# Products of 128 outputs written as two products of 64 in a recommender tower

## What was changed

A new function `by_halves` writes one product of 128 outputs as two of 64: the first 64 columns of the weights to output partitions 0 to 63, the other 64 to partitions 64 to 127, both with the same moving columns. `spread_to`, `spread_first` and the first two dense layers call it. The number of columns, the order of the work and all waits stay.

```diff
+            def by_halves(dst, w, cols, start=True, stop=True):
+                for half in range(2):
+                    last = pe.matmul(dst[half * K:(half + 1) * K, :], w[:, half * K:(half + 1) * K], cols,
+                                     start=start, stop=stop)
+                return last
+
             def spread_to(dst, j, p):
                 for n in range(2):
                     cols = slice(p * PAIR + n * GRP, p * PAIR + (n + 1) * GRP)
-                    last = pe.matmul(dst[:, n * GRP:(n + 1) * GRP], spread_sb[:, j, :], parts_t[:, cols],
-                                     start=True, stop=True)
+                    last = by_halves(dst[:, n * GRP:(n + 1) * GRP], spread_sb[:, j, :], parts_t[:, cols])
                 return last
...
-                pe.matmul(made, select[:, t, :], parts_t[:, half * GRP:(half + 1) * GRP], start=True, stop=True)\
+                by_halves(made, select[:, t, :], parts_t[:, half * GRP:(half + 1) * GRP])\
                     .then_inc(x0b_spread_a if by_act else x0b_spread_v, 1)
...
                 for half, (w, rows_used) in enumerate(((wt1_a, P), (wt1_b, K + D))):
-                    last = pe.matmul(mlp_ps(i, n, 1), w[0:rows_used, n * P:(n + 1) * P],
-                                     features[0:rows_used, half, lo:hi], start=half == 0, stop=half == 1)
+                    last = by_halves(mlp_ps(i, n, 1), w[0:rows_used, n * P:(n + 1) * P],
+                                     features[0:rows_used, half, lo:hi], half == 0, half == 1)
...
                 for n in range(H2 // P):
-                    last = pe.matmul(mlp_ps(i, n, 2), wt2[:, t, n * P:(n + 1) * P], hidden(i, t, 1), start=t == 0,
-                                     stop=t == H1 // P - 1)
+                    last = by_halves(mlp_ps(i, n, 2), wt2[:, t, n * P:(n + 1) * P], hidden(i, t, 1), t == 0,
+                                     t == H1 // P - 1)
```

## The computation

```python
xk = x0
for W in (W0, W1, W2):
    xk = relu(einsum('bmd,bhd,mhk->bkd', x0, xk, W))
    outs.append(sum(xk, axis=2))
z = concatenate(outs, axis=1)
...
h = concatenate([z, dense_ctx], axis=1)
h = maximum(h @ W_top1 + b_top1, 0.0)
h = maximum(h @ W_top2 + b_top2, 0.0)
y = h @ W_top3
```

## Baseline

| | |
|---|---|
| median of 3 runs | 393.71 us (390.82 to 397.21) |
| the profiled execution | 394.68 us, span 392.5 us |
| TensorE busy, products | 339.9 us, 87%, 1,546 products |
| TensorE busy, weight loads | 114.7 us, 29% |
| VectorE busy | 307.5 us, 78% |
| GpSimd busy | 218.5 us, 56% |
| ScalarE busy | 169.0 us, 43% |
| mean granted TensorE clock | 0.966 |

### One profiled run, no edit

How to read it: one execution, slowest core, us unless ns; L and a number is a source line. 1 busy time by engine, 2 the same in 40 slices (tenths; PEclk the granted TensorE clock), 3 DMA queues, 4 the chain that set the end, 5 groups by cost and what they waited for, 6 DMA issues and landing times.

```text
span 392.5 us, 4401 instructions
## 1 busy us (share of the span) xinstructions
PE 339.9 (87%) x1546; PEld 114.7 (29%) x1546; DVE 307.5 (78%) x297; ACT 169.0 (43%) x264; POOL 218.5 (56%) x171
## 2 busy tenths in 40 slices
PE   0033959979996999999999999999999997999977
PEld 0021212322331222333323233332232331333436
DVE  2611599898999787999998989999798776975710
ACT  0123356473634473561734639272373730612111
POOL 2777777771584777949577775796130317700200
PEclk9996889999999999999999999999999998999995
DMA  9411002999299999974999999199999991000000
GB/s 165 60 7 20 7 8 39 291 285 266 64 293 252 258 235 243 254 181 146 296 293 260 275 265 222 54 287 231 233 242 249 251 257 49 3 2 0 0 2 0
DMA packets 23962, 64.25 MB, mean 164 GB/s; under 512 B 12642, under 2 KB 16484, under 8 KB 16708
## 3 DMA queue, kind: packets, MB, share of 16 engines
q1 hardware_dynamic: 10964, 58.84, 58.3%
q10 hardware_dynamic: 8880, 4.08, 5.0%
q0 software_dynamic: 4096, 1.06, 2.6%
HBM read 62.90 MB, written 1.05 MB: 163 GB/s over the span
## 4 chain that ended last, share of the span: by engine, by line
PE 59%; POOL 12%; issue 12%; DMA 7%; DVE 6%; ACT 4%; SPq 1%; ACTq 0%; POOLq 0%; DVEq 0%
PE acc L810 46%; DMA x0b<-x_dram 5%; POOL rows L340 5%; POOL z_g L364 4%; DVE z_v L721 4%; POOL z_g L357 3%; PE q_ps L861 3%; PE x_ps L776 2%; PE x_ps L869 1%; PE q_ps L869 1%; DMA z_g<-base_first 1%; PE q_ps L804 1%; PE q_ps L776 1%; ACT x0b L482 1%; ACT x_ps L445 1%
## 5 line engine op out<-in xcount | busy, mean ns | idle before, releaser
L721 DVE TENSOR_TENSOR z_v<-x_ps,x0b 128x1024 f32<-128x1024 f32 x217 | 251.0, 1215 | 28.3 <-PE acc L810 21.1
L810 PE MATMUL acc<-z_v,w_sb 128*64 128x512 f32 x888 | 214.5, 604 | 8.9 <-DVE z_v L721 8.3
L357 POOL TENSOR_TENSOR z_g<-x_pool,x0b 128x1024 f32<-128x1024 f32 x39 | 94.3, 2437 | 104.2 <-ACT x_pool L470 43.3
L340 POOL DMA_INDIRECT rows<-table,ids_all x96 | 91.2, 950 | 30.3 <-issue 27.6
L810 PEld LDWEIGHTS acc<-z_v,w_sb 128*64 128x64 f32 x888 | 61.5, 138 | 132.2 <-issue 91.7
L445 ACT ACTIVATE x_ps<-acc 64x512 f32<-64x512 f32 x58 | 33.1, 570 | 49.6 <-PE acc L810 49.0
L810 PE MATMUL acc<-z_g,w_sb 128*64 128x512 f32 x156 | 41.7, 608 | 0.9 <-POOL z_g L357 0.7
L364 POOL DMA_INDIRECT z_g<-table,ids_first x32 | 32.8, 1026 | 16.1 <-issue 9.4
L470 ACT ACTIVATE x_pool<-relu_out 64x512 f32<-64x512 f32 x60 | 37.8, 629 | 1.0
L810 PE MATMUL acc<-z_a,w_sb 128*64 128x512 f32 x140 | 36.5, 607 | 0.0
L441 ACT ACTIVATE z_a<-x_ps 128x1024 f32<-128x1024 f32 x21 | 21.5, 1025 | 30.9 <-PE acc L810 24.3
(11 more groups left out here) (76 smaller groups left out, 153.1 us busy)
## 6 DMA issues: line engine op xcount, KB each, us to landing
x0b<-x_dram SPq DMA_DIRECT2D x56, 512.0 KB, 19.6
x0b<-x_dram SPq DMA_DIRECT2D x112, 256.0 KB, 20.6
rows<-table,ids_all POOLq DMA_INDIRECT x96
w_sb<-w ACTq DMA_DIRECT2D x8, 128.0 KB, 5.3
x_dram<-x_t ACTq DMA_DIRECT2D x6, 128.0 KB, 1.9
z_g<-table,ids_first POOLq DMA_INDIRECT x32, 2.4
parts<-w_top ACTq DMA_DIRECT2D x1, 512.0 KB, 27.2
x0b<-w ACTq DMA_DIRECT2D x1, 256.0 KB, 4.8
```

The source lines that it names most:

```text
L340: pool.indirect_dma_start(rows[:, f, :], None, table, bass.IndirectOffsetOnAxis(ids_all[:, c, f:f + 1], 0)).then_inc(gathered, 16)
L357: pool.tensor_tensor(z_g[:, k % RING_G, :], x_pool[:, p, :], x0b[:, p, t, :], ALU.mult).then_inc(z_g_made, 1)
L721: dve.tensor_tensor(z_v[:, k % RING_V, :], x_ps[:, p, :], x0b[:, p, t, :], ALU.mult).then_inc(z_v_made, 1)
L810: last = pe.matmul(acc[grp * K:(grp + 1) * K, p, :], w, z[:, grp * GRP:(grp + 1) * GRP], start=start, stop=stop)
```

## A guess before measuring

TensorE was taken to hold 59% of the chain of waits that sets the end, mostly unchanged layer products. Removed passages (2.4 us) less start-up (1.1) gave 393.7 - 1.3, about 392.4 us; 388 to 397 in 8 cases of 10.

## Timing with the edit

The kernel now needs 3.0% less time.

The changed kernel takes 380.93 us (median of 4 runs, 380.40 to 382.92) against 394.44 us for the kernel before beside it (median of 4, 390.82 to 397.21). The ratio is 0.9696 with a 95% interval of 0.9616 to 0.9777, or 12.0 us of 394.4, between 8.8 and 15.1. The profiled execution has a span of 378.6 us against 392.5, that is 13.9 us less.

What follows compares the result with a forecast made beforehand.

Steps and rivals of the forecast that it cites:

- The sign and the first mechanism: Net gain of 1.3 us, because spreads written by halves no longer make TensorE pass from the whole array to halves.
- That halves overlap: On TensorE, halves already run side by side, so splitting neither doubles nor halves array time; opposite case about 414 us, chance 0.07.
- The price of a passage: Spreads beside layer products: passing from whole array to halves costs about 0.09 us, 2.4 us over some 27 pairs.
- The start-up of the halves: Spreads by halves: up to 0.02 us of start-up for each pair of halves, 54 times, 1.1 us back.
- Which stints were counted: Only the spreads' 12 us on the chain, some 27 pairs, were taken to save a passage each.
- The end: Second dense layer's sixteen 64-column products, paced by weight loads: up to 3 us could go if halves' loads overlap; counted as nothing.
- Waits that swallow the gain: Waits for VectorE, GpSimd and DMA, 25% of the chain, may swallow even the net 1.3 us.

## Review

### Why the prediction was wrong

The forecast was 392.4 us, 1.3 us under the kernel before, with 0.89 on a change within 2%. Measured were 380.93 us and a ratio of 0.9696. The sign and the first mechanism were right, the size was nine times too small. Two steps failed. The price of passing between products of 128 and of 64 outputs was put at 0.09 us and measured 0.25. And the dense layers, which alone in halves brought 6.1 us against 2.8 for the spreads alone, were put at nothing.

**The main cause.** The 12 us have two sources. First, a change of form: each stint (an unbroken run) of products of 128 outputs between the layer products, which run as two halves of 64, cost TensorE 0.25 us at its two borders if it was a bf16 spread, and 0.27 (64 columns) to 0.35 (384 columns) if it was an f32 dense layer. The change took away 39 such stints of spreads and 11 of dense layers. This was shown by putting it back: a product of 128 outputs and 64 columns ahead of each of the 40 spreads made the changed kernel 5.8 us slower (387.50 against 381.68 us) than the same columns as two products of 64. Second, on the dense layers' 64-column pieces, where loading weights sets the pace, the two halves load and multiply side by side: at half clock 32 loads of 64 outputs took 1.79 us where 16 of 128 had taken 3.49, and with only the last 64 rows in halves the stretch from the last layer products to the end fell from 13.86 to 10.3 us, of which some 0.4 us is a clock that stayed full for longer. The dense layers alone in halves brought 6.1 us (ratio 0.9845, 0.9739 to 0.9950), and 8.3 us in the stretch of the trace that holds them; the spreads alone 2.8 us (0.9928, 0.9870 to 0.9986).

**That halves overlap: right.** The forecast read from the layer products that two halves side by side cost what one whole product costs, and gave 0.07 to the case that they do not, with 414 us. A spread takes 0.43 us by halves and took 0.44 whole; the f32 products of 384 columns advance 0.65 us for each product either way. But the working came out right by luck. An f32 product leaves two records in the trace, and the forecast took twelve layer records for twelve products: two halves side by side are four records, 0.86 us, and not 0.455. And it took a whole f32 product of 512 columns for two passes of 0.22 us, the pace of the bf16 spreads; a record of 384 f32 columns takes 0.325 us, so 512 would take about 0.43 (an estimate by the number of columns), and a whole product 0.87. Both sides of the comparison were half too small, and so they still agreed.

The Trainium skill's page "TensorEngine Tiling (Array Packing)", section "Tiling Modes", says that different tiles can load weights and multiply in parallel. The traces agree, with 0.12 us for the four records of two f32 products of 64 outputs, against 0.24 for the two records of one of 128, all of 64 columns and at full clock.

**The price of a passage: a term mis-sized.** The forecast had it at 0.09 us, from a spread that took 0.53 us with layer products behind it and 0.44 with another spread behind it. That is only a part. The rest was hidden in the number taken for the layer products' own pace: twelve records from the end of one stint to the start of the next, 2.73 us, were divided by twelve to 0.2275 us each. The step assumed that a stretch between two stints holds steady pace alone. Without the stints the same twelve take 2.58 us, 0.215 each, so that 0.15 us of the 2.73 belonged to the borders. A stint cost 0.25 us, not 0.09. The pace far from any border stood in the same trace of the kernel before, four records every 0.86 us:

```profile
93.79 1.03 PE L810 MATMUL acc<-z_a,w_sb 128*64 128x512 f32 x4
94.65 1.03 PE L810 MATMUL acc<-z_v,w_sb 128*64 128x512 f32 x4
95.51 1.03 PE L810 MATMUL acc<-z_a,w_sb 128*64 128x512 f32 x4
```

The Trainium skill's page "TensorEngine Tiling (Array Packing)", section "Tiling Modes", says that changing the tiling mode, and not just the tile, drains TensorE. The traces agree in that a change of form and back beside bf16 spreads costs 0.22 to 0.25 us. Whether the price is a drain of fixed length or a weight load that nothing hides is not settled. Dense-layer stints of 384 columns in f32 cost 0.35 us, 0.10 more than spreads, which fits loads of 0.19 us for f32 against 0.10 for bf16. But those of 64 columns, with the same f32 loads, cost 0.27, and an extra f32 product of 128 outputs and 64 columns ahead of each spread lengthened that place by 0.45 us, nearer a fixed price once its own 0.24 us are counted.

**The start-up of the halves: not there.** From 0.455 against 0.44 us the forecast charged each pair of halves 0.02 us, 1.1 us in all. The 0.455 held the same hidden borders; far from them, a pair of layer records advances 0.43 us, and a spread by halves takes no longer than a whole one.

**Which stints were counted: too few.** The forecast counted some 27 spreads on the chain and left out the twelve stints of select spreads in the first chunk and the eleven of the dense layers, whose borders are the dearer ones. Six of them stand among the layer products of the first 64-row piece, where a step of the first dense layer fell from 1.60 to 1.09 us: 0.27 for the borders and 0.24 for halves that run side by side.

**The end: named, and not counted.** The forecast said that up to 3 us could go if loads of the two halves overlap, and put in nothing. It was 3.2 us, and with it about 1.9 on the first 64-row piece (3.5 us less in all, of which six stints at 0.27 are 1.6). The forecast compared two loads of 64 at full clock (0.10 us) with one of 128 at half clock taken to full (0.11). Its 0.05 us a load was a sixth of a row of 0.31 us, and that row reaches to the end of the last load, which takes 0.14 by itself. The starts of the single records show four of the six, two for either half, in pairs 0.055 us apart: the overlap was there, and the mean over the row hid it.

**Waits that swallow the gain: right for the spreads, wrong for the dense layers.** The borders of 39 stints are 9.8 us of TensorE's time (39 x 0.25), and with the spreads alone in halves the kernel gained 2.8 us (0.6 to 5.1). In the traces VectorE waited 8.0 us less for TensorE, but 3.0 more for the loads of the broadcast embeddings; that these loads took the rest fits, and is not shown. The dense layers lie behind the last loads, and there the trace of the changed kernel is 8.2 us shorter, which is about what their own rows add up to (1.6 us on 384 rows, 3.5 and 3.2 on the two pieces of 64).

### What to carry to other kernels

Where a stream of products in one form of the array is broken by a few in another form, count the borders: here each stint of full-width products among half-width ones cost 0.25 to 0.35 us, which the busy time of the neighbours does not show (the layer products have 292.7 us before and 292.9 after), and writing them in the form of the stream cost nothing. Read a stream's steady pace in the middle of a long run of it, not between two interruptions, since both borders then hide in the pace. A local gain counts in full only where that engine ends the chain. Here some 8 us arrived whole behind the last loads; of 9.8 us ahead of them 2.8 arrived, and of 8.8 us put back there (40 x 0.22) 5.8.

### What the runs showed of the hardware that was not expected

- A product's form costs its neighbours: twelve layer records between two spreads took 0.15 us longer, 2.73 against 2.58, though nothing in them changed, when the spreads had 128 outputs.
- An f32 product leaves two records in the trace, each with its own weight load, and a bf16 product one. The extra f32 product of 64 columns cost 0.45 us where the same in bf16 cost 0.22; two records at 0.12 us account for most of the difference.
- Two 64-output products of 64 columns in f32 take half the time of one of 128 outputs, 0.12 against 0.24 us for the same work at full clock, although in long products (384 and 512 columns) both forms take the same time.
- Three traces that are the same program up to one mark reached it at 335.07, 330.56 and 333.95 us. Effects under some 4 us have to be read from a stretch of the trace, or timed often.
